# Expert tiles of 384 rows in place of 256, with first-layer blocks and turned rows in five shared PSUM banks

## The chip, the cores and the metric

One core of one Trainium2 chip runs the whole program. The metric is the device time in microseconds (us) of one execution. TensorE multiplies, ScalarE and VectorE read its results from PSUM, GpSimd (POOL in the profile) issues gathers and scatters, SyncE (SP) issues the other transfers.

## The reference

The input is x (4096 rows of 256) and a sparse 4096 x 4096 adjacency matrix.

```
x = x + attention(layernorm(x), adj)            # softmax over the few neighbours of each row
z = layernorm(x)
logits = z @ W_router                            # 8 experts
choose the two largest; combine = their softmax, renormalised to the two
for e in range(8):
    h = relu(z @ W1[e] + b1[e])                  # 256 -> 1024
    out += combine[:, e] * (h @ W2[e] + b2[e])   # 1024 -> 256
x = x + out
```

Every row goes to two of eight experts, so 8192 rows are to be multiplied, about 1024 for each expert. The attention stage is not touched by the change; the expert stage is.

## The kernel before

**Up to the experts.** The attention stage and the routing fill the first half of the span. Rows after attention stand in `x_all`; they are stored to `out` (L403), normalised, and scattered by POOL to `expert_in`, a DRAM buffer with a region for each expert. VectorE then turns the counts into a plan (L1073 to L1091): how many tiles each expert has, how many came before it, and for TensorE a packed word with full tiles and a possible half tile. The scatter of one last packed tile (L538, L540) is what the first load of rows waits for (L444).

**A tile.** `T` is 256 rows, `TS` is 2 parts of 128. An expert with n rows has ceil(n / 256) tiles; where at most 128 rows are left for the last one, TensorE runs it with one part (`tile(.., 1)`, L1470), while the other engines treat it as a full one. All values are split into a rounded high part and a low rest, so that three products give nearly full precision.

On TensorE (L1418 to L1459) a tile is: `first(hc)` for eight blocks of 128 hidden columns, six matmuls each with the tile's rows as moving columns, into one of four PSUM banks (`psH[:, hc % 4]`); `second(hc)`, three blocks behind (`LAG`), for each part one matmul of 512 columns and one of 256 into `psE`; and, after block 7, `rows_turned` for the next tile, four transposes into a bank of its own (`psX`). After the last `first` three `second` remain.

- ScalarE (L1662 on) evicts each block twice with relu and bias, to `h_f` (L1666) and rounded to `h_hi` (L1667), then `x_hi` of the next tile (L1652).
- VectorE (L1144 on) makes `h_lo = h_f - h_hi` (L1155). In the first two tiles of an expert it also splits the next expert's weights (L1137, L1142), in every second block. Ahead of block 4 it adds the previous tile's rows (`add_rows`, L1131), which needs `acc`, the old rows of `out`, gathered by POOL. After block 7 come `x_lo` (L1109) and `marks` (L1112), then `y_part` and `y_sum` (L1166, L1169) for the finished tile.
- POOL (L570 to L608) scatters the added rows of a tile (L586), one indirect transfer per part, then gathers the old rows for the next (L577). At a change of expert the gather waits until the scatters have landed (`after`, L575), since both experts may have the same row.
- SP (L434 to L472) loads each tile's rows once `x_in` is read, and the weights two experts ahead.

The loops over tiles have counts from the plan, read by each engine by `value_load`; on TensorE an expert is a loop over the full tiles and an `If` for the shorter one.

Of the kernel before, what the change touches and what calls it, by code (L numbers as in the profile page):

```python
# [23 lines left out]
F32 = mybir.dt.float32  # L24
F32R = mybir.dt.float32r
# [7 lines left out]
I32 = mybir.dt.int32  # L33
ALU = mybir.AluOpType
# [6 lines left out]
E = 8  # L41
# [18 lines left out]
T = 256  # L60
TS = T // P
MAX_TILES = 2 * N // T + E
# [10 lines left out]
def attention_and_experts(nc, x, adj, Wq, Wk, Wv, Wr, W1, b1, W2, b2, out):  # L73
# [11 lines left out]
    with ctx:  # L85
# [5 lines left out]
        x_all = sb("x_all", [P, NT, C], F32)  # L91
# [20 lines left out]
        tile_n = sb("tile_n", [1, MAX_TILES], I32)  # L112
# [46 lines left out]
        att = ExitStack()  # L159
        adj_even = sb("adj_even", [P, NT, GT * P], U8, att)  # L160
# [72 lines left out]
        first_rows = (z_flat[:, 4096:4096 + C], z_flat[:, 4096 + C:4096 + C + CX])  # L233
        more_rows_out = (xt[:], prod[:].rearrange("p k c -> p (k c)")[:, 0:CX])
        ffn = ExitStack()
        w1_raw = sb("w1_raw", [P, CC, H], F32, ffn)
# [6 lines left out]
        x_lo = sb("x_lo", [P, CC, T], F32R, ffn)  # L243
# [3 lines left out]
        h_hi = sb("h_hi", [P, HC, T], F32R, ffn)  # L247
        h_lo = sb("h_lo", [P, HC, T], F32R, ffn)
        y_out = sb("y_out", [P, TS, C], F32, ffn)
        y_part = sb("y_part", [P, TS, C], F32, ffn)  # L250
        y_sum = sb("y_sum", [P, TS, C], F32, ffn)
        acc = sb("acc", [P, TS, C], F32, ffn)
# [7 lines left out]
        psX = ps("psX", [P, 512], F32, ffnp)  # L260
        psH = ps("psH", [P, 4, 512], F32, ffnp)
# [109 lines left out]
        def _(sp):  # L371
# [58 lines left out]
            sp.wait_ge(attention_done, 1)  # L430
            load_weights(0, 0)
# [14 lines left out]
            def tiles(e, weights):  # L446
                count = sp.value_load(plan[0:1, 0, bass.ds(e, 1)], min_val=1, max_val=N // T)
# [27 lines left out]
        def _(pool):  # L475
# [14 lines left out]
            pool.iota(tile_n[:], pattern=[[1, MAX_TILES]], base=0, channel_multiplier=0).then_inc(route_consts, 1)  # L490
# [102 lines left out]
            def tiles(e, following):  # L593
                count = pool.value_load(plan[0:1, 0, bass.ds(e, 1)], min_val=1, max_val=N // T)
# [16 lines left out]
        def _(dve):  # L611
# [462 lines left out]
            link(dve.tensor_scalar(plan_i[:, 0], plan_f[:, 0], float(T - 1), None, ALU.add))  # L1074
            link(dve.tensor_scalar(plan_i[:, 1], plan_i[:, 0], T.bit_length() - 1, None, ALU.logical_shift_right))
            link(dve.tensor_copy(plan_f[:, 1], plan_i[:, 1]))
            link(dve.tensor_scalar(plan_f[:, 2], plan_f[:, 1], 1.0, None, ALU.max))
# [5 lines left out]
            link(dve.tensor_tensor(plan_f[:, 6], row_end[:, 1], iota_f[:, 1], ALU.subtract))  # L1083
            link(dve.scalar_tensor_tensor(plan_f[:, 7], plan_f[:, 2], float(T), plan_f[:, 6], ALU.mult, ALU.subtract))
            link(dve.tensor_scalar(plan_f[:, 7], plan_f[:, 7], float(P), None, ALU.is_ge))
            link(dve.tensor_tensor(plan_f[:, 8], plan_f[:, 2], plan_f[:, 7], ALU.subtract))
            link(dve.tensor_scalar(plan_f[:, 8], plan_f[:, 8], 1.0, None, ALU.max))
            link(dve.tensor_tensor(plan_f[:, 7], plan_f[:, 2], plan_f[:, 8], ALU.subtract))
            link(dve.scalar_tensor_tensor(plan_f[:, 8], plan_f[:, 8], 2.0, plan_f[:, 7], ALU.mult, ALU.add))
            link(dve.scalar_tensor_tensor(plan_f[:, 8], plan_f[:, 0], float(1 << PACK_B), plan_f[:, 8], ALU.mult, ALU.add))  # L1090
            dve.tensor_copy(plan[:, 5], plan_f[0:1, 8]).then_inc(planned, 1)  # L1091
            dve.memset(acc[:], 0.0).then_inc(acc_clear, 1)
# [14 lines left out]
            def rest_of_x(n):  # L1107
                dve.wait_ge(xh_ready, n + 1)
                dve.tensor_tensor(x_lo[:].rearrange("p k t -> p (k t)"), psX[:], x_hi[:].bitcast(F32).rearrange("p k t -> p (k t)"),  # L1109
                                  ALU.subtract).then_inc(xl_ready, 1)  # L1110
                wait_alone(dve, tok_taken, n + 1)
                dve.tensor_copy(marks[:], x_in[:, :, TOK:TOK + 2].bitcast(U32)).then_inc(marks_ready, 1)  # L1112
# [31 lines left out]
            def tile(n, e, split=None, first=False, alone=None):  # L1144
                for hc in range(HC):
                    if hc == HC // 2:
                        if not first:
                            add_rows(n)
                        gate_of(n, e)
                    splitting = split is not None and hc % 2 == 1  # L1150
                    c = (split or 0) * (SPLITS // 2) + hc // 2
                    if splitting:
                        next_weights_hi(e, c)
                    dve.wait_ge(hf_ready, n * HC + hc + 1 + 4)
                    dve.tensor_tensor(h_lo[:, hc, :], h_f[:, hc, :], h_hi[:, hc, :].bitcast(F32), ALU.subtract).then_inc(hl_ready, 1)  # L1155
                    if splitting:
                        next_weights_lo(e, c)
# [13 lines left out]
            def count_of(e):  # L1171
                return dve.value_load(plan[0:1, 0, e:e + 1], min_val=1, max_val=N // T)
# [20 lines left out]
        def _(pe):  # L1193
# [224 lines left out]
            def rows_turned(n):  # L1418
                wait_alone(pe, xin_loaded, n * 16 + 16)
                if not isinstance(n, int):  # L1420
                    wait_alone(pe, xl_ready, n)
                for q in range(TS):
                    for k in range(CC):
                        last = pe.transpose(psX[:, k * T + q * P:k * T + (q + 1) * P], x_in[:, q, k * P:(k + 1) * P], ident[:])  # L1424
                last.then_inc(x_ps, 1)
            rows_turned(0)

            def tile(n, b, parts):
# [4 lines left out]
                def first(hc):  # L1433
                    wait_alone(pe, hf_ready, n * HC + hc + 1)
                    m = slice(hc * P, (hc + 1) * P)
                    for k in range(CC):
                        pe.matmul(psH[:, hc % 4, cols], w1_hi[:, b, k, m], x_hi[:, k, cols], start=(k == 0), stop=False)  # L1437
                        pe.matmul(psH[:, hc % 4, cols], w1_hi[:, b, k, m], x_lo[:, k, cols], start=False, stop=False)  # L1438
                        last = pe.matmul(psH[:, hc % 4, cols], w1_lo[:, b, k, m], x_hi[:, k, cols], start=False, stop=(k == CC - 1))  # L1439
                    last.then_inc(h_ps, 1)  # L1440
# [20 lines left out]
            def tiles(e, b):  # L1461
                packed = pe.value_load(plan[0:1, 5, bass.ds(e, 1)], min_val=2, max_val=(MAX_TILES << PACK_B) + 2 * (N // T) + 1)
                before = pe.snap(packed >> PACK_B)
                full = pe.snap((packed >> 1) & ((1 << (PACK_B - 1)) - 1))
                half = pe.snap(packed & 1)
# [3 lines left out]
                with pe.If(half > 0):  # L1469
                    tile(before + full, b, 1)  # L1470
# [5 lines left out]
        def _(act):  # L1476
# [179 lines left out]
            def count_of(e):  # L1656
                return act.value_load(plan[0:1, 0, e:e + 1], min_val=1, max_val=N // T)
# [4 lines left out]
            def tile_of(n, e):  # L1662
                for hc in range(HC):
                    wait_alone(act, hl_ready, n * HC + hc + 1)
                    act.wait_ge(h_ps, n * HC + hc + 1)
                    act.activation(h_f[:, hc, :], psH[:, hc % 4, 0:T], ACT.Relu, bias=b1T[:, e * HC + hc:e * HC + hc + 1])  # L1666
                    act.activation(h_hi[:, hc, :], psH[:, hc % 4, 0:T], ACT.Relu, bias=b1T[:, e * HC + hc:e * HC + hc + 1]).then_inc(hf_ready, 1)  # L1667
# [31 lines left out]
```

## Time and profile before

| | |
|---|---|
| runs | 864.25, 864.40, 864.59 us; median 864.4 |
| profiled execution, span | 861.9 us |
| TensorE busy | 703.8 us (82%) |
| VectorE busy | 574.9 us (67%) |
| ScalarE busy | 455.0 us (53%) |
| POOL busy | 425.2 us (49%) |

The profile comes from an execution of its own. The span goes from its first instruction to its last one; its own device time isn't listed, so the span is set beside the median of the three runs, 2.5 us above it. Matmuls overlap in the array, and the mean duration of one is longer than the distance between the starts of two; distances are read from the timeline.

### The profile page before, as it was taken

Reading aid. Unit: us, or ns where it says so; the run is one execution under the profiler, and the core shown is the slowest. Engines: PE = TensorE matmul, PEld = TensorE weight load, DVE = VectorE, ACT = ScalarE, POOL = GpSimd, SP = SyncE. Lnnn points to the kernel's source line nnn. Section 1 sums busy time; section 2 is a strip of 40 time slices with the busy share of each in tenths; the row PEclk is TensorE's granted clock in tenths of the full one; section 3 lists DMA queues with packets and bytes.
Section 4 is the critical chain, followed back from the end, with each engine's and each line's share of the span. In section 5 each row is a group of like instructions: output and inputs, shape, how many; then the busy total and the mean of one; then the engine's idle time right before and its main releaser. Section 6 shows DMA issues by size and latency. Waiting matters only on the chain.

```text
span 861.9 us, 22858 instructions
## 1 busy us (share of the span) xinstructions
PE 703.8 (82%) x6398; PEld 639.6 (74%) x6399; DVE 574.9 (67%) x2058; ACT 455.0 (53%) x1286; POOL 425.2 (49%) x482
## 2 busy tenths in 40 slices
PE   2549999999987814351999999999999999999994
PEld 1448888888876514351898998888989889898993
DVE  8746766667877789146666857668576766766554
ACT  2636555566556305312656566555655566566563
POOL 2077777777760387775144434343334334344443
PEclk9999999999998855565899999999999999999997
DMA  9885255533121123568432331422333142122121
GB/s 294 264 214 127 61 131 145 136 96 74 42 83 49 37 80 102 172 210 276 152 122 65 95 117 50 159 71 96 121 107 122 49 156 73 51 73 62 52 66 34
DMA packets 89587, 96.73 MB, mean 112 GB/s; under 512 B 10427, under 2 KB 78533, under 8 KB 89404
## 3 DMA queue, kind: packets, MB, share of 16 engines
q1 hardware_dynamic: 70860, 61.46, 24.2%
q0 software_dynamic: 18672, 34.66, 12.8%
q8 instruction: 20, 0.33, 0.2%
q14 instruction: 35, 0.29, 0.1%
HBM read 82.25 MB, written 30.33 MB: 131 GB/s over the span
## 4 chain that ended last, share of the span: by engine, by line
PE 57%; issue 12%; DMA 8%; POOL 8%; DVE 8%; ACT 4%; SPq 1%; POOLq 1%; DVEq 1%; ACTq 0%
PE psE L1448 10%; PE psY L1252 9%; PE psH L1437 5%; PE psH L1439 5%; PE psH L1438 5%; DMA acc<-out,tok_next 5%; PE psE L1450 5%; PE psQ L1262 4%; PE psQ L1241 4%; POOL expert_in L530 3%; PE codes L1215 3%; PE psT L1224 2%; POOL out L586 2%; PE psX L1424 2%; POOL nbr L513 1%
## 5 line engine op out<-in xcount | busy, mean ns | idle before, releaser
L1666 ACT ACTIVATE z_all<-psH,b1T 128x256 f32<-128x256 f32 x296 | 142.3, 481 | 161.9 <-PE psH L1439 161.9
L1448 PE MATMUL psE<-w_parts,h_hi 128*128 128x512 f32 x552 | 209.7, 406 | 2.9 <-DVE h_lo L1155 2.3
L502 POOL DMA_INDIRECT nbr<-xn_rows,idx x160 | 164.4, 1028 | 83.8 <-issue 81.0
L1155 DVE TENSOR_TENSOR h_lo<-z_all,h_hi 128x256 fp32r<-128x256 f32 x296 | 122.4, 423 | 83.5 <-ACT h_hi L1667 83.0
L1437 PE MATMUL psH<-x_hi,w_hi 128*128 128x256 f32 (+1 forms) x592 | 166.3, 281 | 11.0 <-issue 6.5
L1439 PE MATMUL psH<-x_hi,w_lo 128*128 128x256 f32 (+1 forms) x592 | 166.0, 280 | 0.0
L1438 PE MATMUL psH<-x_lo,w_hi 128*128 128x256 f32 (+1 forms) x592 | 165.8, 280 | 0.0
L1450 PE MATMUL psE<-w_parts,h_lo 128*128 128x256 f32 x552 | 154.9, 281 | 0.0
L1667 ACT ACTIVATE h_hi<-psH,b1T 128x256 fp32r<-128x256 f32 x296 | 141.8, 479 | 0.0
L586 POOL DMA_INDIRECT out<-y_out,tok_now x74 | 76.9, 1039 | 114.3 <-DVE y_out L1131 98.3
L1437 PEld LDWEIGHTS psH<-x_hi,w_hi 128*128 128x128 f32 x592 | 112.4, 190 | 22.5 <-issue 14.9
L1448 PEld LDWEIGHTS psE<-w_parts,h_hi 128*128 128x128 f32 x552 | 103.8, 188 | 20.3 <-issue 5.0
L1439 PEld LDWEIGHTS psH<-x_hi,w_lo 128*128 128x128 f32 x592 | 112.5, 190 | 0.0
L1438 PEld LDWEIGHTS psH<-x_lo,w_hi 128*128 128x128 f32 x592 | 112.5, 190 | 0.0
L1450 PEld LDWEIGHTS psE<-w_parts,h_lo 128*128 128x128 f32 x552 | 104.3, 189 | 0.0
L577 POOL DMA_INDIRECT acc<-out,tok_next x74 | 77.3, 1045 | 48.2 <-POOL tok_next L572 33.5
L530 POOL DMA_INDIRECT expert_in<-late,pos x64 | 67.6, 1056 | 57.6 <-DVE pos L1018 38.7
L700 DVE CUSTOM_DVE_ANT_0 prod<-q_sb,nbr 128x256 f32<-128x256 f32 x160 | 58.2, 422 | 54.0 <-DMA nbr<-xn_rows,idx 28.7
L1252 PEld LDWEIGHTS psY<-diag,nbr 128*128 128x128 f32 x640 | 81.3, 201 | 7.1 <-ACT diag L1517 5.2
L1252 PE MATMUL psY<-diag,nbr 128*128 128x128 f32 x640 | 81.2, 285 | 5.1 <-ACT diag L1517 5.1
L582 POOL COPY tok_now<-tok_next 128x2 uint32<-128x2 uint32 x37 | 8.3, 223 | 102.4 <-DMA acc<-out,tok_next 102.4
L1241 PE MATMUL psQ<-wqk,xT 128*128 128x256 f32 x128 | 38.1, 422 | 17.8 <-ACT xT L1528 17.8
(335 smaller groups left out, 1173.5 us busy)
## 6 DMA issues: line engine op xcount, KB each, us to landing
w_raw<-in_L_ffn_W SPq DMA_DIRECT2D x16, 1024.0 KB, 5.5
x_in<-expert_in SPq DMA_DIRECT2D x38, 260.0 KB
adj_even<-in_adj SPq DMA_DIRECT2D x4, 2048.0 KB
late<-in_adj SPq DMA_DIRECT2D x4, 2048.0 KB
x_all<-in_x SPq DMA_DIRECT2D x4, 1024.0 KB, 9.0
xn_rows<-z_all SPq DMA_DIRECT2D x4, 1024.0 KB
out<-x_all SPq DMA_DIRECT2D x4, 1024.0 KB
expert_in<-pad_row SPq DMA_DIRECT2D x8, 390.0 KB, 5.2
```

The lines of the kernel that those rows point to most:

```text
L502: pool.indirect_dma_start(nbr[:, u * K + k, :], None, xn_rows, bass.IndirectOffsetOnAxis(ap=idx[:, u, k:k + 1], axis=0), bounds_check=ROW0 ...
L530: pool.indirect_dma_start(expert_in, bass.IndirectOffsetOnAxis(ap=pos[:, b, c, u:u + 1], axis=0), xg[:, b, u, :], None, bounds_check=E * R ...
L586: pool.indirect_dma_start(out, bass.IndirectOffsetOnAxis(ap=tok_now[:, q:q + 1], axis=0), y_out[:, q, :], None, bounds_check=N - 1, oob_is ...
L1155: dve.tensor_tensor(h_lo[:, hc, :], h_f[:, hc, :], h_hi[:, hc, :].bitcast(F32), ALU.subtract).then_inc(hl_ready, 1)
L1252: last = pe.matmul(psY[:, c * P:(c + 1) * P], nbr[:, u * K + k, c * P:(c + 1) * P], diag[:, u % 2 * K + k, :], start=(k == 0), stop=(k == ...
L1437: pe.matmul(psH[:, hc % 4, cols], w1_hi[:, b, k, m], x_hi[:, k, cols], start=(k == 0), stop=False)
L1438: pe.matmul(psH[:, hc % 4, cols], w1_hi[:, b, k, m], x_lo[:, k, cols], start=False, stop=False)
L1439: last = pe.matmul(psH[:, hc % 4, cols], w1_lo[:, b, k, m], x_hi[:, k, cols], start=False, stop=(k == CC - 1))
L1448: pe.matmul(psE[:, q, :], h_hi[:, hc, m], w2_parts[:, b, hc].rearrange("p s c -> p (s c)"), start=(hc == 0), stop=False)
L1450: last = pe.matmul(psE[:, q, 0:C], h_lo[:, hc, m], w2_parts[:, b, hc, 0, :], start=False, stop=(hc == HC - 1))
L1666: act.activation(h_f[:, hc, :], psH[:, hc % 4, 0:T], ACT.Relu, bias=b1T[:, e * HC + hc:e * HC + hc + 1])
L1667: act.activation(h_hi[:, hc, :], psH[:, hc % 4, 0:T], ACT.Relu, bias=b1T[:, e * HC + hc:e * HC + hc + 1]).then_inc(hf_ready, 1)
```

## The change

The tile is 384 rows, three parts. An expert with p parts of 128 rows (at least three) has ceil(p / 3) tiles; where p leaves a rest of one or two, TensorE runs the last tile with two parts. The six turned quarters of the next tile go to banks 3 and 4 of a ring of five, which the first layer's blocks use too. `psE` grows to three banks. To make room, `x_all` is released after attention, and the weights' first load and the clearing of `acc` wait until its rows are stored.

```diff
-T = 256
+T = 384
 TS = T // P
-MAX_TILES = 2 * N // T + E
+RING = 5
+XS = RING - CC
+MAX_COUNT = -(-N // T)
+MAX_TILES = (2 * N + E * (T - 1)) // T
+THIRD_B = 9
+THIRD = -(-(1 << THIRD_B) // TS)
...
-        x_all = sb("x_all", [P, NT, C], F32)
...
+        x_all = sb("x_all", [P, NT, C], F32, att)
...
-        psX = ps("psX", [P, 512], F32, ffnp)
-        psH = ps("psH", [P, 4, 512], F32, ffnp)
+        psH = ps("psH", [P, RING, 512], F32, ffnp)
+        psX = psH[:, XS:RING, 0:T]
         psE = ps("psE", [P, TS, 512], F32, ffnp)
...
             sp.wait_ge(attention_done, 1)
+            sp.wait_ge(x2_stored, 16 * (NT // QT))
             load_weights(0, 0)
...
+            link(dve.tensor_scalar(plan_i[:, 0], plan_f[:, 0], float(P - 1), None, ALU.add))
+            link(dve.tensor_scalar(plan_i[:, 1], plan_i[:, 0], P.bit_length() - 1, None, ALU.logical_shift_right))
+            link(dve.tensor_scalar(plan_f[:, 1], plan_i[:, 1], float(TS), None, ALU.max))
+            link(dve.tensor_scalar(plan_i[:, 0], plan_f[:, 1], float(TS - 1), float(THIRD), ALU.add, ALU.mult))
+            dve.tensor_scalar(plan_i[:, 1], plan_f[:, 1], float(THIRD), None, ALU.mult)
+            link(dve.tensor_scalar(plan_i[:, 0], plan_i[:, 0], THIRD_B, None, ALU.logical_shift_right))
+            link(dve.tensor_scalar(plan_i[:, 1], plan_i[:, 1], THIRD_B, None, ALU.logical_shift_right))
...
+            link(dve.tensor_tensor(plan_f[:, 7], plan_f[:, 1], plan_i[:, 1], ALU.add))
+            link(dve.scalar_tensor_tensor(plan_f[:, 8], plan_f[:, 0], float(1 << PACK_B), plan_f[:, 7], ALU.mult, ALU.add))
             dve.tensor_copy(plan[:, 5], plan_f[0:1, 8]).then_inc(planned, 1)
+            dve.wait_ge(x2_stored, 16 * (NT // QT))
             dve.memset(acc[:], 0.0).then_inc(acc_clear, 1)
...
-                    dve.wait_ge(hf_ready, n * HC + hc + 1 + 4)
+                    dve.wait_ge(hf_ready, n * HC + hc + 1 + HC)
...
                 wait_alone(pe, xin_loaded, n * 16 + 16)
-                if not isinstance(n, int):
-                    wait_alone(pe, xl_ready, n)
+                wait_alone(pe, hf_ready, n * HC + RING)
                 for q in range(TS):
                     for k in range(CC):
-                        last = pe.transpose(psX[:, k * T + q * P:k * T + (q + 1) * P], x_in[:, q, k * P:(k + 1) * P], ident[:])
+                        last = pe.transpose(psX[:, k, q * P:(q + 1) * P], x_in[:, q, k * P:(k + 1) * P], ident[:])
...
                 def first(hc):
-                    wait_alone(pe, hf_ready, n * HC + hc + 1)
+                    if hc < XS:
+                        wait_alone(pe, hf_ready, n * HC + hc + 1 + RING)
+                    elif hc >= RING:
+                        wait_alone(pe, hf_ready, n * HC + hc + 1 + HC - RING)
                     m = slice(hc * P, (hc + 1) * P)
                     for k in range(CC):
-                        pe.matmul(psH[:, hc % 4, cols], w1_hi[:, b, k, m], x_hi[:, k, cols], start=(k == 0), stop=False)
+                        pe.matmul(psH[:, hc % RING, cols], w1_hi[:, b, k, m], x_hi[:, k, cols], start=(k == 0), stop=False)
...
-                full = pe.snap((packed >> 1) & ((1 << (PACK_B - 1)) - 1))
-                half = pe.snap(packed & 1)
+                full = pe.snap((packed >> 2) & ((1 << (PACK_B - 2)) - 1))
+                rest = pe.snap(packed & 3)
                 wait_alone(pe, w_split, e * SPLITS + SPLITS)
                 with pe.Fori(0, full) as i:
                     tile(before + i, b, TS)
-                with pe.If(half > 0):
-                    tile(before + full, b, 1)
+                with pe.If(rest > 0):
+                    tile(before + full, b, TS - 1)
...
-            act.sem_inc(hf_ready, 4)
+            act.sem_inc(hf_ready, HC)
```

The other edits carry the new sizes: `psH[:, hc % RING]` for `psH[:, hc % 4]`, `x_hi` and `x_lo` in the shape of `psX`, the bounds of the counts, and a new order of the buffers in memory.

## Rows read from the trace of the kernel before

**Rows 1.** expert stage, TensorE's groups by shape: line, engine, operation, names, shapes, count | busy us, mean ns

```profile
L1437 PE MATMUL psH<-x_hi,w_hi 128*128 128x256 f32 x512 | 145.6, 284 | 11.0 <-issue 6.5 <-DVE x_lo L1109 4.5
...
L1437 PE MATMUL psH<-x_hi,w_hi 128*128 128x128 f32 x80 | 20.7, 258 | 0.0
```

**Rows 2.** L1437 by stretch, one per expert: from:to, us, busy (count), clock, DMA share, GB/s

```profile
409.00:469.50 60.50, 23.05 (x80) 0.95 0.36 118
...
528.00:577.80 49.80, 18.14 (x64) 1.00 0.30 97
```

**Rows 3.** timeline of TensorE in a full tile: start us, us, engine, line, operation

```profile
607.61 0.40 PE L1448 MATMUL psE<-w_parts,h_hi 128*128 128x512 f32 x1
...
607.85 0.28 PE L1450 MATMUL psE<-w_parts,h_lo 128*128 128x256 f32 x1
607.97 0.28 PE L1437 MATMUL psH<-x_hi,w_hi 128*128 128x256 f32 x1
```

**Rows 4.** timeline of TensorE: first matmul, turned rows, last matmul

```profile
411.07 0.55 PE L1437 MATMUL psH<-x_hi,w_hi 128*128 128x256 f32 x1 [1.74 <-DVE x_lo L1109]
...
457.52 0.60 PE L1424 MATMUL psX<-ident,x_in 128*128 128x128 f32 x4
...
479.40 0.60 PE L1424 MATMUL psX<-ident,x_in 128*128 128x128 f32 x4
...
802.55 0.60 PE L1424 MATMUL psX<-ident,x_in 128*128 128x128 f32 x4
...
814.23 0.60 PE L1424 MATMUL psX<-ident,x_in 128*128 128x128 f32 x4
...
848.83 0.28 PE L1450 MATMUL psE<-w_parts,h_lo 128*128 128x256 f32 x1
```

**Rows 5.** timeline of the weight loads at two changes of expert; in brackets the idle time before

```profile
470.15 0.19 PEld L1437 LDWEIGHTS psH<-x_hi,w_hi 128*128 128x128 f32 x1 [1.45 <-issue]
...
529.12 0.19 PEld L1437 LDWEIGHTS psH<-x_hi,w_hi 128*128 128x128 f32 x1 [1.93 <-issue]
```

**Rows 6.** busy time of PE, PEld, DVE, ACT, POOL, then clock: the rise

```profile
413.00:415.00 2.00, 2.00 (x12) 2.00 (x12) 1.00 (x3) 1.47 (x4) 1.07 (x2) 0.53 0.86 286
```

**Rows 7.** waits of the weight loads, expert stage: us in total, times, longest

```profile
PEld psH L1437 <- issue: 14.9, 13, 2.1
...
PEld psE L1448 <- issue: 5.0, 12, 0.7
```

**Rows 8.** groups of ScalarE and VectorE, expert stage

```profile
L1666 ACT ACTIVATE z_all<-psH,b1T 128x256 f32<-128x256 f32 x296 | 142.3, 481 | 161.9 <-PE psH L1439 161.9
...
L1155 DVE TENSOR_TENSOR h_lo<-z_all,h_hi 128x256 fp32r<-128x256 f32 x296 | 122.4, 423 | 83.5 <-ACT h_hi L1667 83.0 <-issue 0.3
...
L1109 DVE TENSOR_TENSOR x_lo<-psX,x_hi 128x512 fp32r<-128x512 f32 x38 | 26.1, 687 | 15.7 <-ACT x_hi L1652 15.7
```

**Rows 9.** timeline of VectorE, y_out around a change of expert

```profile
534.29 0.87 DVE L1131 SCALAR_TENSOR_TENSOR y_out<-y_sum,gate,acc 128x256 f32<-128x256 f32 x2
...
547.34 0.89 DVE L1131 SCALAR_TENSOR_TENSOR y_out<-y_sum,gate,acc 128x256 f32<-128x256 f32 x2 [0.83 <-DMA acc<-out,tok_next]
```

**Rows 10.** timeline of VectorE and POOL at the end

```profile
844.74 0.88 DVE L1131 SCALAR_TENSOR_TENSOR y_out<-y_sum,gate,acc 128x256 f32<-128x256 f32 x2 [0.28 <-issue]
...
850.00 0.74 DVE L1169 TENSOR_TENSOR y_sum<-psE,y_part 128x256 f32<-128x256 f32 x2
...
853.69 0.88 DVE L1131 SCALAR_TENSOR_TENSOR y_out<-y_sum,gate,acc 128x256 f32<-128x256 f32 x2 [2.94 <-DMA acc<-out,tok_next]
...
855.10 1.01 POOL L586 DMA_INDIRECT out<-y_out,tok_now  x1 [1.70 <-DVE y_out L1131]
...
856.42 0.99 POOL L586 DMA_INDIRECT out<-y_out,tok_now  x1 [0.31 <-issue]
```

**Rows 11.** timeline of the DMA queue of SyncE: store of x, weights' load

```profile
358.25 0.37 SPq L403 DMA_DIRECT2D out<-x_all  x1
...
392.08 1.38 SPq L407 DMA_DIRECT2D w_raw<-in_L_ffn_W  x2
```

More of the change, by code:

```diff
@@ L111, in attention_and_experts @@
         plan_f = sb("plan_f", [P, 9, E], F32)
-        tile_n = sb("tile_n", [1, MAX_TILES], I32)
+        tile_n = sb("tile_n", [1, NT], I32)
         plan_i = sb("plan_i", [P, 2, E], I32)
@@ L230, in attention_and_experts @@
         att.close()
-        first_rows = (z_flat[:, 4096:4096 + C], z_flat[:, 4096 + C:4096 + C + CX])
+        first_rows = (z_flat[:, 5120:5120 + C], z_flat[:, 5120 + C:5120 + C + CX])
         more_rows_out = (xt[:], prod[:].rearrange("p k c -> p (k c)")[:, 0:CX])
         ffn = ExitStack()
+        h_hi = sb("h_hi", [P, HC, T], F32R, ffn)
+        h_lo = sb("h_lo", [P, HC, T], F32R, ffn)
+        y_out = sb("y_out", [P, TS, C], F32, ffn)
+        acc = sb("acc", [P, TS, C], F32, ffn)
+        x_lo = sb("x_lo", [P, CC, T], F32R, ffn)
         w1_raw = sb("w1_raw", [P, CC, H], F32, ffn)
@@ L242, in attention_and_experts @@
         x_hi = sb("x_hi", [P, CC, T], F32R, ffn)
-        x_lo = sb("x_lo", [P, CC, T], F32R, ffn)
         h_f = z_all[:].rearrange("p t c -> p (t c)")[:, 0:HC * T].rearrange("p (k t) -> p k t", t=T)
         b2_rows = z_all[:].rearrange("p t c -> p (t c)")[:, HC * T:HC * T + E * C].rearrange("p (e c) -> p e c", c=C)
-        h_hi = sb("h_hi", [P, HC, T], F32R, ffn)
-        h_lo = sb("h_lo", [P, HC, T], F32R, ffn)
-        y_out = sb("y_out", [P, TS, C], F32, ffn)
         y_part = sb("y_part", [P, TS, C], F32, ffn)
         y_sum = sb("y_sum", [P, TS, C], F32, ffn)
-        acc = sb("acc", [P, TS, C], F32, ffn)
         marks = sb("marks", [P, TS, 2], U32, ffn)
@@ L446, in tiles @@
             def tiles(e, weights):
-                count = sp.value_load(plan[0:1, 0, bass.ds(e, 1)], min_val=1, max_val=N // T)
+                count = sp.value_load(plan[0:1, 0, bass.ds(e, 1)], min_val=1, max_val=MAX_COUNT)
                 before = 0
@@ L489, in _ @@
             pool.iota(tok_i[:], pattern=[[P, NT]], base=0, channel_multiplier=1).then_inc(route_consts, 1)
-            pool.iota(tile_n[:], pattern=[[1, MAX_TILES]], base=0, channel_multiplier=0).then_inc(route_consts, 1)
+            pool.iota(tile_n[:], pattern=[[1, NT]], base=0, channel_multiplier=0).then_inc(route_consts, 1)
             pool.wait_ge(zeroed, 2)
@@ L593, in tiles @@
             def tiles(e, following):
-                count = pool.value_load(plan[0:1, 0, bass.ds(e, 1)], min_val=1, max_val=N // T)
+                count = pool.value_load(plan[0:1, 0, bass.ds(e, 1)], min_val=1, max_val=MAX_COUNT)
                 before = pool.value_load(plan[0:1, 1, bass.ds(e, 1)], min_val=0, max_val=MAX_TILES)
@@ L1073, in _ @@
             link(dve.tensor_tensor(plan_f[:, 0], row_end[:, 1], iota_f[:, 1, :], ALU.subtract))
[L1074 to L1077, printed above, removed]
+            link(dve.tensor_scalar(plan_i[:, 0], plan_f[:, 0], float(P - 1), None, ALU.add))
[5 more added lines that the diff above has]
+            link(dve.tensor_scalar(plan_i[:, 1], plan_i[:, 1], THIRD_B, None, ALU.logical_shift_right))
+            link(dve.tensor_copy(plan_f[:, 2], plan_i[:, 0]))
             link(dve.tensor_tensor_scan(plan_f[:, 3], ones[:, 0:E], plan_f[:, 2], 0.0, ALU.mult, ALU.add))
@@ L1108, in rest_of_x @@
                 dve.wait_ge(xh_ready, n + 1)
-                dve.tensor_tensor(x_lo[:].rearrange("p k t -> p (k t)"), psX[:], x_hi[:].bitcast(F32).rearrange("p k t -> p (k t)"),
-                                  ALU.subtract).then_inc(xl_ready, 1)
+                dve.tensor_tensor(x_lo[:], psX, x_hi[:].bitcast(F32), ALU.subtract).then_inc(xl_ready, 1)
                 wait_alone(dve, tok_taken, n + 1)
@@ L1171, in count_of @@
             def count_of(e):
-                return dve.value_load(plan[0:1, 0, e:e + 1], min_val=1, max_val=N // T)
+                return dve.value_load(plan[0:1, 0, e:e + 1], min_val=1, max_val=MAX_COUNT)
             def before_of(e):
@@ L1433, in first @@
                 def first(hc):
-                    wait_alone(pe, hf_ready, n * HC + hc + 1)
+                    if hc < XS:
+                        wait_alone(pe, hf_ready, n * HC + hc + 1 + RING)
+                    elif hc >= RING:
+                        wait_alone(pe, hf_ready, n * HC + hc + 1 + HC - RING)
                     m = slice(hc * P, (hc + 1) * P)
                     for k in range(CC):
-                        pe.matmul(psH[:, hc % 4, cols], w1_hi[:, b, k, m], x_hi[:, k, cols], start=(k == 0), stop=False)
-                        pe.matmul(psH[:, hc % 4, cols], w1_hi[:, b, k, m], x_lo[:, k, cols], start=False, stop=False)
-                        last = pe.matmul(psH[:, hc % 4, cols], w1_lo[:, b, k, m], x_hi[:, k, cols], start=False, stop=(k == CC - 1))
+                        pe.matmul(psH[:, hc % RING, cols], w1_hi[:, b, k, m], x_hi[:, k, cols], start=(k == 0), stop=False)
+                        pe.matmul(psH[:, hc % RING, cols], w1_hi[:, b, k, m], x_lo[:, k, cols], start=False, stop=False)
+                        last = pe.matmul(psH[:, hc % RING, cols], w1_lo[:, b, k, m], x_hi[:, k, cols], start=False, stop=(k == CC - 1))
                     last.then_inc(h_ps, 1)
@@ L1461, in tiles @@
             def tiles(e, b):
[L1462 removed]
+                packed = pe.value_load(plan[0:1, 5, bass.ds(e, 1)], min_val=TS + 1, max_val=(MAX_TILES << PACK_B) + N // P + MAX_COUNT)
                 before = pe.snap(packed >> PACK_B)
[L1464 to L1465 removed]
+                full = pe.snap((packed >> 2) & ((1 << (PACK_B - 2)) - 1))
+                rest = pe.snap(packed & 3)
                 wait_alone(pe, w_split, e * SPLITS + SPLITS)
@@ L1651, in part_of_x @@
                 act.wait_ge(x_ps, n + 1 + 1)
-                act.copy(x_hi[:].rearrange("p k t -> p (k t)"), psX[:]).then_inc(xh_ready, 1)
+                act.copy(x_hi[:], psX).then_inc(xh_ready, 1)
                 act.activation(less_exp[:], x_in[:, :, LESS], ACT.Exp).then_inc(less_ready, 1)
@@ L1656, in count_of @@
             def count_of(e):
-                return act.value_load(plan[0:1, 0, e:e + 1], min_val=1, max_val=N // T)
+                return act.value_load(plan[0:1, 0, e:e + 1], min_val=1, max_val=MAX_COUNT)
             def before_of(e):
@@ L1665, in tile_of @@
                     act.wait_ge(h_ps, n * HC + hc + 1)
-                    act.activation(h_f[:, hc, :], psH[:, hc % 4, 0:T], ACT.Relu, bias=b1T[:, e * HC + hc:e * HC + hc + 1])
-                    act.activation(h_hi[:, hc, :], psH[:, hc % 4, 0:T], ACT.Relu, bias=b1T[:, e * HC + hc:e * HC + hc + 1]).then_inc(hf_ready, 1)
+                    act.activation(h_f[:, hc, :], psH[:, hc % RING, 0:T], ACT.Relu, bias=b1T[:, e * HC + hc:e * HC + hc + 1])
+                    act.activation(h_hi[:, hc, :], psH[:, hc % RING, 0:T], ACT.Relu, bias=b1T[:, e * HC + hc:e * HC + hc + 1]).then_inc(hf_ready, 1)
                 part_of_x(n + 1)
```

8 lines of the change are left out of this document (removed).

## The prediction

> **What bounds the kernel now.** I read the page's engine table first (TensorE has the largest share), then the groups of instructions of the expert stage. The first layer's matmuls come in two widths, 512 of L1437 at 256 columns and 80 at 128 [rows 1]; a tile issues 16 of them, so there are 32 tiles of 256 rows and 5 tiles of 128 rows, 69 parts of 128 rows in all. The table by expert has five stretches with x80 (five tiles) and three with x64 (four tiles) [rows 2]: with five half tiles, five experts have 9 parts and three (the third, fourth and fifth) have 8. Next the timeline of TensorE. In a full tile a matmul of 512 columns is followed 0.24 us later, one of 256 columns 0.12 us later [rows 3]. The turned rows mark the tiles: 802.55 to 814.23 is 11.68 us [rows 4], and this is 48 x 0.117 (first layer) + 16 x 0.352 (a pair of the second layer, 512 and 256 columns) + 4 x 0.11 (transposes) = 5.62 + 5.63 + 0.44 = 11.69. So in a tile without stall nothing but TensorE counts. A full and a half tile together, 457.52 to 479.40, take 21.88 us [rows 4], and in them the weight load stands idle for 1.45 us ahead of 470.15 [rows 5], 1.33 of it more than the usual distance; the half tile is 21.88 - 1.33 - 11.69 = 8.86 us, and without its second layer (8 x 0.352) and transposes its 48 first-layer matmuls cost 5.6 us, as much as at 256 columns. That is what the half tiles waste.
>
> From the first matmul at 411.07 to the end of the last at 849.11 [rows 4] are 438.0 us. Work: 32 x 11.69 + 5 x 8.86 = 418.4. The other 19.6 are accounted for: 1.9 for the half clock until about 414.9 [rows 6]; 12.8 of weight-load idle before the first layer (14.9 less the 2.1 at the very start) and 5.0 before the second [rows 7]. Of the 12.8, 10.1 lie at the seven changes of expert (1.45, 1.93, 1.00, 1.39, 1.00, 1.9 and 1.45; the first two are [rows 5]), 2.7 at five other tile starts.
>
> **The change part by part.**
>
> Tiles. An expert of 9 parts becomes three full tiles, one of 8 parts two full and a last one with two parts: 21 tiles of 384 and 3 whose TensorE work is 256 wide, 24 in place of 37. The parts multiplied stay 69, so the second layer keeps its 552 pairs. A first-layer matmul of 384 columns is not in the trace. From below: its array time if the excess over columns at the 2.4 GHz level (0.107 for 256, so 0.010) stays constant, 0.160 + 0.010 = 0.170. From above: the excess of the 512 wide one (0.235 - 0.213 = 0.022), 0.182. Half way between the rows at 256 and 512 is 0.175, and I take that.
> A full tile is then 48 x 0.175 + 24 x 0.352 + 6 x 0.11 = 8.40 + 8.45 + 0.66 = 17.51 us; the one of two parts 5.62 + 5.63 + 0.66 = 11.91. Sum 21 x 17.51 + 3 x 11.91 = 403.4, against 418.4: 15.0 us less. Nearly all of it (14.0) is the five half-empty columns' worth of first layer, 5 x 2.81; a full part costs 5.84 in either tile. With 0.170 the sum is 5.0 lower, with 0.182 it is 7.1 higher.
> The Trainium skill, in "TensorE: Matmul & The Clock Gate", section "Back-to-back issue gap", gives N / 2.4 + 2.5 ns, which would be an estimated 0.1625 us for 384. The rows here, 0.117 and 0.24, lie above it, so I leave it to a rival.
>
> Evictions and splits. ScalarE evicts a block twice at 481 ns, VectorE makes h_lo in 423 ns, and x_lo with 512 columns takes 687 [rows 8], so 1.03 ns per further column. At 384: two evictions at most 2 x 0.61 and h_lo 0.56 per block, against a TensorE block time of 6 x 0.175 + 3 x 0.352 = 2.11. Both engines had 1.0 and 0.42 against 1.41; all this stays beside TensorE. In a tile that also splits the next weights VectorE now has 8 x 0.56 + 4 x 1.15 (a difference at x_lo's 0.69 and a cast, estimated at two thirds of it) + x_lo 0.95 + nine operations of 0.45 on y + 0.7 for the gate = 14.8 us in 17.5, where before it had 8 x 0.42 + 4.6 + 0.69 + 6 x 0.45 + 0.7 = 12.1 in 11.7. It was over, and this is what the five idle tile starts and part of the 5.0 us show; with cover of 2.7 us it goes. Were that cover gone, the price is the old one, 7.7 us. In the tile of two parts ScalarE and VectorE still work on 384 columns, at 2 x 0.61 beside 1.41 per block: little is left, and I allow 0.3 us for each of the three, 1.0 in all.
>
> Five shared banks. A first-layer block waits for the eviction five blocks back in place of four, which is looser. Rows are turned after block 7, into the banks of blocks 3 and 4, evicted long before (the wait is for five evictions). New is that blocks 3 and 4 can't start before x_lo is read out, but all blocks wait for x_lo anyway. Behind the turning lie three second-layer steps: 3 x 1.06 = 3.2 us in place of 2.1, for x_hi (some 0.8) and x_lo (0.95) on queues that also hold the last eviction: cover 1 us. Nothing added.
>
> The adding of rows. POOL's round trip (y_out, scatters, gathers of acc, y_out again) takes 534.29 to 547.34 = 13.05 us around a change of expert [rows 9], more than a tile, and VectorE waits there, ahead of its h_lo for block 4; that is the rest of the 5.0 us. With one scatter and one gather more at a pitch of 1.32 [rows 10] it is 15.7 us in a tile of 17.5, if the landing stays. So that stall goes too, with 1.8 us to spare.
>
> Changes of expert stay: the instruction order at them is the same (loop end, a branch, one value load). Full ones 1.00 and 1.39, those after a shorter last tile 1.45 and 1.93; now four experts that have a successor end full and three do not: 9.6 us.
>
> Start. The x_in load is half as large again (0.3, an estimate), two more transposes at the half clock (twice 2 x 0.11, so 0.4), x_hi and x_lo 0.25 us each: 1.2 to 1.3 us later. The half clock then costs its 1.9 us as before. The planning chain on VectorE is two operations shorter, hidden by the row scatters that x_in waits for. The added wait for the stored x rows costs nothing: the last store is issued at 358.25, the weights' load at 392.08 [rows 11]. Bounds of the start: 0 to 3.
>
> End. Now the last gather lands late, y_sum is done at 850.74 and y_out starts at 853.69, 8.95 us after the y_out before it [rows 10]. The new last tile is a full one: y_out of the tile before it starts after four blocks, some 11 us ahead of TensorE's end, and the trip of 8.95 + 2.64 = 11.6 lands before y_sum is made. Then from TensorE's end 1.63 (to the end of y_sum as now) + 0.7 (two more operations) + 1.41 (853.69 to 855.10) + 2.64 to the third scatter + 5.48 from the last scatter's start to the span's end = 11.9 us, against 12.8.
>
> Sum: work 403.4, overhead 1.9 + 9.6 + 1.0 = 12.5, together 415.9. Last matmul at 411.07 + 1.3 + 415.9 = 828.3, span 840.2, which is 21.7 less than 861.9. The runs' median of 864.4 lies 2.5 above the span; I keep that: **842.7**.
>
> **Rivals.**
> (a) The waits on VectorE and POOL don't go: gain only from the half tiles. 864.4 - 15 + 1.3 = 850.7. For: POOL's and VectorE's order is unchanged. Against: the slack above.
> (b) The round trip becomes the period. If the landing grows by as much as the issue does, the trip is 13.05 + 5.3 = 18.4 us, 0.9 over a tile in some 14 tiles: 842.7 + 12.6 = 855.3. For it is VectorE's wait of 0.83 us for acc [rows 9]; against, that TensorE runs three blocks ahead of h_lo.
> (c) The page's rule holds for width 384: 1008 matmuls x 0.0125 = 12.6 less: 830.1.
> (d) Slower than before: a matmul of 384 columns takes what 512 take. Place: the 1008 first-layer matmuls. Price: 0.235 - 0.175 = 0.060 each, 60 us: 903 (842.7 + 60.5). It decides from 0.175 + 21.7 / 1008 = 0.197 us each. For it: 128 columns cost as much as 256, so time does not follow columns everywhere. Against: below 256 a floor explains that, and 512 is just twice 256.
>
> **How the numbers follow.** Forecast 0.72 (838 to 849 by the bounds of the matmul and the start), (a) 0.12, (b) 0.07, (c) 0.04, (d) 0.05. The range takes in (a) and half of what lies between it and (b): 836 to 852. A change below 0.2% (1.7 us) can't be told from none. Faster 0.94, within 0.2% 0.01, slower 0.05.
>
> **What would show it.** In the changed kernel: first-layer matmuls starting every 0.17 to 0.18 us; turned rows 17.5 us apart; 24 tiles; the stage from first to last matmul near 416 us; no idle before the second layer, and seven idle spots of 1.0 to 1.9 us before the first; VectorE's waits on acc gone from where h_lo follows; the first scatter of the last tile 4 us after TensorE's end. A pitch over 0.182, or tile distances above 18 us with VectorE waiting for acc, would make the prediction wrong.

## The result and the profile after

The changed kernel takes 835.6 us (835.2 to 837.0, four runs) beside 864.3 us before; the ratio is 0.9665, with a 95% interval of 0.9651 to 0.9679. Its profiled execution has a span of 833.6 us. The forecast was 842.7, with a range from 836 to 852: the direction held, and the time lies 0.4 us below the range. As the account below shows, the changes of expert were put far too high and the tiles and the end a little too high; the start was put too low, and this hid part of the miss.

TensorE's groups in the expert stage (line, engine, operation, names, shapes, count, busy us, mean ns of one, idle time before):

```profile
L1443 PE MATMUL psH<-x_hi,w_hi 128*128 128x384 f32 x336 | 114.2, 340 | 3.0 <-DVE x_lo L1114 2.2 <-issue 0.5
...
L1443 PE MATMUL psH<-x_hi,w_hi 128*128 128x256 f32 x48 | 13.4, 279 | 0.0
```

336 / 16 = 21 full tiles and 48 / 16 = 3 shorter ones, as counted from [rows 2]; before it was 512 and 80 in [rows 1]. The timeline of TensorE (start, us), some first-layer matmuls of a full tile, then the turned rows of two neighbouring tiles:

```profile
440.14 0.34 PE L1445 MATMUL psH<-x_hi,w_lo 128*128 128x384 f32 x1
440.32 0.34 PE L1443 MATMUL psH<-x_hi,w_hi 128*128 128x384 f32 x1
440.50 0.34 PE L1444 MATMUL psH<-x_lo,w_hi 128*128 128x384 f32 x1
...
432.89 0.60 PE L1427 MATMUL psH<-ident,x_in 128*128 128x128 f32 x4
...
450.28 0.49 PE L1427 MATMUL psH<-ident,x_in 128*128 128x128 f32 x3
```

A matmul of 384 columns starts every 0.17 to 0.18 us, and a full tile takes 17.39 us (450.28 - 432.89) where a tile of 256 rows took 11.68 [rows 4]: 5.80 us per part against 5.84. Full tiles hardly gained. This distance is the same to 0.02 us in most full tiles, also in most of those in which VectorE splits weights.

What the weight loads waited for, the whole expert stage (in total, times, longest), and the loads at three of the seven changes of expert:

```profile
PEld psH L1443 <- issue: 4.5, 5, 2.6
...
523.79 0.19 PEld L1443 LDWEIGHTS psH<-x_hi,w_hi 128*128 128x128 f32 x1 [0.32 <-issue]
...
618.70 0.19 PEld L1443 LDWEIGHTS psH<-x_hi,w_hi 128*128 128x128 f32 x1 [0.77 <-issue]
...
770.34 0.19 PEld L1443 LDWEIGHTS psH<-x_hi,w_hi 128*128 128x128 f32 x1
```

Against [rows 7] the 5.0 us before the second layer are gone altogether, and of 14.9 us before the first layer 4.5 are left, 2.6 of them at the very start. Of the three loads, the first two are at changes where the loop over pairs of experts turns back: 0.32 after a full tile, and 0.77 after a shorter one, where [rows 5] has 1.93. At 770.34, a change after a full tile without that turn, there is no idle; in the kernel before it was 1.00. The changes of expert, put at 9.6 us, cost 1.9.

The start, on the queues of POOL and SyncE (the empty rows behind each expert's rows are `expert_in<-pad_row`; the other rows are POOL's last scatter, and the load of the first tile):

```profile
378.59 12.76 SPq L426 DMA_DIRECT2D expert_in<-pad_row  x8
...
403.83 0.97 POOL L544 DMA_INDIRECT expert_in<-z_all,pos_p  x1 [5.43 <-issue]
...
409.70 0.37 SPq L444 DMA_DIRECT2D x_in<-expert_in  x1
...
expert_in<-pad_row SPq DMA_DIRECT2D x8, 520.0 KB, 6.9
```

The same in the kernel before:

```profile
399.55 0.97 POOL L538 DMA_INDIRECT expert_in<-z_all,pos_p  x1 [1.36 <-issue]
...
expert_in<-pad_row SPq DMA_DIRECT2D x8, 390.0 KB, 5.2
```

There the first tile was loaded at 405.43. Now POOL stands still for 5.43 us, and the first first-layer matmul comes at 416.81 in place of 411.07 [rows 4].

The end, on VectorE and POOL:

```profile
822.51 0.27 PE L1456 MATMUL psE<-w_parts,h_lo 128*128 128x256 f32 x1
...
822.13 1.12 DVE L1170 TENSOR_TENSOR y_part<-psE,z_all 128x256 f32<-128x256 f32 x3 [0.57 <-PE psE L1456]
...
823.17 1.07 DVE L1173 TENSOR_TENSOR y_sum<-psE,y_part 128x256 f32<-128x256 f32 x3
824.29 1.28 DVE L1135 SCALAR_TENSOR_TENSOR y_out<-y_sum,gate,acc 128x256 f32<-128x256 f32 x3
...
825.69 1.03 POOL L592 DMA_INDIRECT out<-y_out,tok_now  x1 [2.11 <-DVE y_out L1135]
```

VectorE's first operation on y starts 0.7 us ahead of TensorE's end. In both kernels the result of each part is released by itself; in the kernel before, VectorE was still busy with x_lo and marks and started 0.2 us behind TensorE's end. Now y_out follows y_sum at once; in [rows 10] it waited 2.94 us for the old rows. The first scatter comes 2.9 us after TensorE's end, not 4.

### The profile page after: what moved, and what is told of

It reads as the page before. It is cut to its first block, busy times and chain, and to the rows that moved or that the text cites. A ratio compares the mean times of both kernels' runs of the same rounds, so it can differ in the third digit from the quotient of the medians.

```text
span 833.6 us, 19659 instructions
## 1 busy us (share of the span) xinstructions
PE 683.7 (82%) x5772; PEld 623.9 (75%) x5773; DVE 548.1 (66%) x1868; ACT 415.7 (50%) x1052; POOL 419.6 (50%) x452
## 4 chain that ended last, share of the span: by engine, by line
PE 74%; issue 7%; POOL 6%; DVE 5%; ACT 4%; DMA 3%; SPq 1%; POOLq 0%; DVEq 0%; ACTq 0%
PE psE L1454 15%; PE psY L1256 9%; PE psH L1443 8%; PE psH L1444 8%; PE psH L1445 8%; PE psE L1456 8%; PE psQ L1266 4%; PE psQ L1245 4%; POOL expert_in L536 4%; PE codes L1219 3%; PE psT L1228 3%; PE psH L1427 2%; POOL nbr L519 1%; PE psL L1356 1%; ACT xT L1534 1%
## 5 line engine op out<-in xcount | busy, mean ns | idle before, releaser
L1672 ACT ACTIVATE z_all<-psH,b1T 128x384 f32<-128x384 f32 x192 | 112.1, 584 | 166.7 <-PE psH L1445 166.7
L1159 DVE TENSOR_TENSOR h_lo<-z_all,h_hi 128x384 fp32r<-128x384 f32 x192 | 106.6, 558 | 101.1 <-ACT h_hi L1673 96.8
L1443 PE MATMUL psH<-x_hi,w_hi 128*128 128x384 f32 (+1 forms) x384 | 127.6, 332 | 3.0 <-DVE x_lo L1114 2.2
L1444 PE MATMUL psH<-x_lo,w_hi 128*128 128x384 f32 (+1 forms) x384 | 127.6, 332 | 0.0
L1445 PE MATMUL psH<-x_hi,w_lo 128*128 128x384 f32 (+1 forms) x384 | 127.2, 331 | 0.0
L1673 ACT ACTIVATE h_hi<-psH,b1T 128x384 fp32r<-128x384 f32 x192 | 110.8, 577 | 0.0
L1443 PEld LDWEIGHTS psH<-x_hi,w_hi 128*128 128x128 f32 x384 | 72.9, 190 | 9.7 <-issue 4.5
L1444 PEld LDWEIGHTS psH<-x_lo,w_hi 128*128 128x128 f32 x384 | 73.1, 190 | 0.0
L1445 PEld LDWEIGHTS psH<-x_hi,w_lo 128*128 128x128 f32 x384 | 72.8, 190 | 0.0
L1523 ACT ACTIVATE diag<-ident,p 128x128 f32<-128x128 f32 x160 | 50.3, 389 | 1.0
```

Source lines behind the costliest of these rows:

```text
L1443: pe.matmul(psH[:, hc % RING, cols], w1_hi[:, b, k, m], x_hi[:, k, cols], start=(k == 0), stop=False)
L1444: pe.matmul(psH[:, hc % RING, cols], w1_hi[:, b, k, m], x_lo[:, k, cols], start=False, stop=False)
L1445: last = pe.matmul(psH[:, hc % RING, cols], w1_lo[:, b, k, m], x_hi[:, k, cols], start=False, stop=(k == CC - 1))
L1672: act.activation(h_f[:, hc, :], psH[:, hc % RING, 0:T], ACT.Relu, bias=b1T[:, e * HC + hc:e * HC + hc + 1])
L1673: act.activation(h_hi[:, hc, :], psH[:, hc % RING, 0:T], ACT.Relu, bias=b1T[:, e * HC + hc:e * HC + hc + 1]).then_inc(hf_ready, 1)
```

## The experiments

Two things had to be settled: why the changes of expert became nearly free, and why the start moved by 5.7 us. Then the parts of the sum that came out right were tried too, since terms can be right by accident. From each kernel's own trace, "the stage" below is the time from the first first-layer matmul to the end of the last matmul: 438.0 us before, 406.0 after.

**The lag of the second layer, in the new kernel.**

```diff
-            LAG = 3
+            LAG = 2
```

> The new kernel with the second layer two blocks behind the first in place of three (LAG 2). Theory A (cover): at a change of expert TensorE's first matmul can't start before a fixed time after the last h_lo of the old expert (2.6 us, or 3.0 us where the loop over expert pairs turns back; 1.9 and 2.3 after a shorter last tile), and it is idle for what the second-layer work still queued does not cover. With a lag of 2 that work shrinks by one step of 1.06 us (0.70 in a shorter tile): idle of about 0.7 us at a full change, 1.1 where the loop turns back, 1.0 to 1.5 after a shorter tile; in all 6 to 7 us more than the new kernel, 842. Distance from h_lo to first matmul unchanged. Theory B (the changes became free because the new tile loop's branches are other instructions): no change at the expert changes, 835 to 836. Both: between tiles of one expert x_lo is ready some 0.1 us before or after it is needed, up to 0.1 us a tile.

Measured: 857.5 us, ratio to before 0.9918 (0.9901 to 0.9936), so 22 us slower than the new kernel and not 6 to 7. At the changes theory A held: the idle time is back, and at a change like the old one TensorE's first matmul comes the same time after the last h_lo. VectorE and TensorE at the change from the seventh to the eighth expert, this kernel:

```profile
788.30 0.56 DVE L1159 TENSOR_TENSOR h_lo<-z_all,h_hi 128x384 fp32r<-128x384 f32 x1 [1.53 <-ACT h_hi L1673]
...
791.49 0.41 PE L1443 MATMUL psH<-x_hi,w_hi 128*128 128x384 f32 x1 [0.52 <-issue]
```

h_lo ends at 788.86, the matmul starts 2.63 us later. The change at 578 us of the kernel before also goes from an even expert to an odd one, after a full tile:

```profile
575.42 0.42 DVE L1155 TENSOR_TENSOR h_lo<-z_all,h_hi 128x256 fp32r<-128x256 f32 x1 [0.98 <-ACT h_hi L1667]
...
578.47 0.36 PE L1437 MATMUL psH<-x_hi,w_hi 128*128 128x256 f32 x1 [0.71 <-issue]
```

h_lo ends at 575.84, and 2.63 us later the matmul starts, again. In the new kernel the change at 770 us is of this kind:

```profile
766.90 0.56 DVE L1159 TENSOR_TENSOR h_lo<-z_all,h_hi 128x384 fp32r<-128x384 f32 x1 [1.53 <-ACT h_hi L1673]
...
770.45 0.34 PE L1443 MATMUL psH<-x_hi,w_hi 128*128 128x384 f32 x1
```

The distance is 2.99 us, without idle: the work still queued is longer than the 2.63 us that are needed. After a shorter last tile, which runs behind a branch (the `If`) and not in the loop, the distance is 1.90 us (at one change 1.92) in all three kernels, and 2.3 to 2.4 where the loop over pairs also turns back. With the lag of two the weight loads' idle was 0.7 to 1.1 us longer at every change than in the new kernel, 6.0 us in all, as theory A had it. The other 16 us were not expected: the distance of turned rows is 18.0 us in full tiles in place of 17.4. With two steps behind the turning, x_lo is late at every tile (the first matmul comes 0.4 us after its end, at ordinary tile starts too), and second-layer steps find h_lo late. The waits of this kernel's weight loads:

```profile
PEld psH L1443 <- issue: 17.3, 24, 2.6
...
PEld psE L1454 <- issue: 10.3, 26, 0.9
```

Idle spots before the first layer went from 5 to 24, one for each tile, and those before the second layer from none to 26.

**The lag one step longer, in the old kernel.** By a second edit, turning the rows then also waits for the h_lo that the fifth step would have waited for, since the gate's inputs are reused behind it.

```diff
-            LAG = 3
+            LAG = 4
...
                     if hc == HC:
+                        wait_alone(pe, hl_ready, n * HC + 5 + HC)
                         rows_turned(n + 1)
```

> The old kernel (256 rows) with the second layer four blocks behind the first (LAG 4); the turning of rows waits for the same h_lo as before. Theory A (cover): one more second-layer step is queued at a change of expert, 0.70 us after a full tile and 0.35 after a half one; the idle times of 1.00, 1.39 and 1.01 become 0.3, 0.7 and 0.3, those of 1.45, 1.93, 1.9, 1.46 become 0.35 less: 3.5 us. The waits before the second layer and at tiles that split weights shrink too, by up to 4 us. In all 857 to 861. Theory B: the changes of expert keep their idle times; 862 to 864 with the other waits shrunk.

Measured: 862.5 us, ratio 0.9969 (0.9959 to 0.9979), 2.8 us faster than before on the same chip (865.3). By the time alone this is what theory B had named, so the trace has to decide. The change at 578 us of the old kernel, here:

```profile
576.18 0.42 DVE L1155 TENSOR_TENSOR h_lo<-z_all,h_hi 128x256 fp32r<-128x256 f32 x1 [0.98 <-ACT h_hi L1668]
...
579.22 0.19 PEld L1437 LDWEIGHTS psH<-x_hi,w_hi 128*128 128x128 f32 x1 [0.30 <-issue]
```

h_lo ends at 576.60, the first matmul starts at 579.25, 2.65 us later, and the idle is 0.30 us where it was 1.00. The other changes lost 0.7 us after full tiles and 0.3 to 0.5 after half ones, 3.9 us in all where theory A had 3.5. The waits ahead of the second layer are gone, but 11.7 us of new idle stand in 16 places ahead of the turned rows, where the wait was added, and so the stage shrank only from 438.0 to 436.4 us. With this and the run before it, theory B falls: the branches are the old ones, and the idle shrinks or grows with the work queued.

**Fewer empty rows, in the new kernel.** The buffer of an expert keeps its size. 384 rows cover these counts; in general T + P are needed, since a packed tile can still add up to 128 rows behind the empty ones' start.

```diff
-PAD = T + P
+PAD = T
```

> The new kernel with 384 empty rows written behind each expert's rows in place of 512 (the amount of the old kernel; enough for these counts, not for any). Theory: the new kernel's expert stage starts late because POOL's last scatter waits for these writes, eight of 520 KB in place of 390 KB, and the weights' first load queues behind them; the start of the last scatter goes back from 403.8 to about 399.6, the first matmul from 416.8 to 412.4, the time from 835.6 to 831.2. Rival (the start is late because of the larger load of rows and the new wait for the stored rows ahead of the weights): no change.

Measured: 832.4 us, ratio 0.9629 (0.9611 to 0.9647) against 0.9665 for the new kernel; the intervals touch, and the traces decide. The last scatter starts at 398.24, after an idle of 0.75 us in place of 5.43, and the first matmul at 411.95 (416.81 with 512 empty rows), 4.9 us earlier, and the stage is 406.3 us, nearly unchanged. The later start is the empty rows' doing.

**More empty rows, in the old kernel.**

```diff
-PAD = T + P
+PAD = T + 2 * P
```

> The old kernel with 512 empty rows written behind each expert's rows in place of 384, the amount of the new kernel, and nothing else. Theory: the last scatter and the weights' first load wait for 1 MB more of writes; the first matmul goes from 411.1 to 415 to 416 and the time from 864.4 to 868 to 869. Rival (the later start of the new kernel comes from something else): no change.

Measured: 868.1 us, ratio 1.0059 (1.0045 to 1.0073), 4.7 us slower than before on the same chip (863.4). POOL and TensorE in this kernel:

```profile
403.08 0.97 POOL L538 DMA_INDIRECT expert_in<-z_all,pos_p  x1 [5.22 <-issue]
...
414.30 0.55 PE L1437 MATMUL psH<-x_hi,w_hi 128*128 128x256 f32 x1 [1.74 <-DVE x_lo L1109]
```

POOL's idle of 5.22 us is that of the new kernel (5.43), and the first matmul is 3.2 us later than in [rows 4], somewhat less than the 4 to 5 expected. The first matmul itself varies from trace to trace: in the four traces of the old kernel with 384 empty rows it comes at 410.6 to 412.9 us. POOL's idle separates the two sizes clearly: 0.5 to 1.4 us in the six traces with 384 empty rows, 5.2 to 5.6 in the five with 512. Of the 5.7 us by which the new kernel starts later than [rows 4], 4.3 lie ahead of the last scatter (403.83 against 399.55); the other 1.5 lie between the scatter and the first matmul, where the longer load, turning and splitting had been put at 1.3.

**The half tiles run as full ones, in the old kernel.**

```diff
-                    tile(before + full, b, 1)
+                    tile(before + full, b, TS)
```

> The old kernel with TensorE treating the five half tiles as full ones (same result, more work). Theory: a first-layer matmul of 128 columns costs as much as one of 256, so only the second layer's 5 x 8 x 0.352 = 14.1 us are added, less some 1.8 us of idle at the four changes that follow a half tile and then follow a full one: 876 to 877. Rival (first-layer time follows the columns, and the half tiles wasted nothing): 5 x 5.6 = 28 us added, 890.

Measured: 871.9 us, ratio 1.0081 (1.0066 to 1.0097), 7 us slower, on the side of the theory and below its number. The stage grew by 9.5 us, from 438.0 to 447.5. The second layer's 14.1 us are in it. The idle at the four changes behind these tiles fell by 1.2 us each, not by 0.45: such a tile still runs behind the branch, the distance from h_lo stays 1.90 (2.3 where the loop turns back), and a full tile leaves more work queued. 14.1 - 4.7 = 9.4. At the end 2.8 us are won, since in the longer last tile VectorE waits 0.66 us for the old rows in place of 2.94: the span ends 10.0 us after TensorE in place of 12.8. The rival's 28 us are out of reach. The first layer of a half tile had cost nearly as much as that of a full one.

**One more wait in POOL's round trip, in both kernels.**

```diff
-                        rows_of_tile(before + i, False)
+                        rows_of_tile(before + i, True)
```

> The new kernel with one cost added to POOL's round trip: within an expert too, the gather of the next tile's old rows waits until the scatters of the last tile have landed, 2.3 us of landing and about 1 us around it for each of the 16 tiles that don't follow a change of expert. Theory (the round trip has slack in a tile of 17.4 us: POOL waits for y_out 4.5 us a tile on average): the wait is absorbed, at most 2 us more in all, 835 to 838. Rival (the round trip still sets the pace where weights are split): 16 x 3.3 = 53 us at most, and 10 us or more if only the splitting tiles feel it.

> The old kernel with the same added wait, for its 29 tiles that don't follow a change of expert. Theory: the trip was 13.0 us beside weight splitting and 9 elsewhere in a tile of 11.7, so the wait is paid nearly in full beside the splitting tiles (7 x 3.3) and by some 0.5 us in the other 22: 864.4 + 23 + 11 = about 890 to 905. Rival (the old round trip wasn't a bound): within 3 us of 864.

Measured: 835.4 us in the new kernel, ratio 0.9669 (0.9654 to 0.9684), the same as without; 867.8 in the old one, ratio 1.0041 (1.0026 to 1.0056), 3.7 us slower: far from 890, and just above the 3 us of the rival. The waits of POOL and VectorE, first in the new kernel:

```profile
POOL acc L583 <- DMA out<-y_out,tok_now: 34.1, 16, 2.2
```

and in the old one:

```profile
POOL acc L577 <- DMA out<-y_out,tok_now: 59.1, 28, 2.7
...
DVE y_out L1131 <- DMA acc<-out,tok_next: 38.2, 26, 4.2
```

The wait was there, 34.1 and 59.1 us in all. The new kernel swallows its 34.1 us without a trace: VectorE never waits for acc in it. In the old one VectorE waited 38.2 us for acc where it had waited 21.0, and little of the added 17 reached TensorE: the stage grew by 2.0 us and the end by 1.2. That the round trip was longer than a tile [rows 9] is true, but its price for TensorE was small.

**The shared banks undone, in the new kernel.**

```diff
-RING = 5
-XS = RING - CC
+RING = 3
+XS = RING
...
-        psX = psH[:, XS:RING, 0:T]
+        psXb = ps("psXb", [P, CC, 512], F32, ffnp)
+        psX = psXb[:, :, 0:T]
...
-                wait_alone(pe, hf_ready, n * HC + RING)
+                if not isinstance(n, int):
+                    wait_alone(pe, xl_ready, n)
...
-                        wait_alone(pe, hf_ready, n * HC + hc + 1 + RING)
+                        wait_alone(pe, hf_ready, n * HC + (HC - 2, HC - 1, HC - 3)[hc] + 1)
```

> The new kernel with the sharing of banks undone: the turned rows have two banks of their own, and the first layer's blocks a ring of three. Theory (the depth of the ring doesn't bind: a block's two evictions take 0.95 us against 2.11 of TensorE per block, and only the first four blocks of a tile come at 1.05 us each): 835 to 837, less than 1 us of waits where block 3 needs block 0's bank. Rival (five banks are what removed TensorE's waits): the 5 us before the second layer and some 3 us at tile starts come back, 840 or more.

Measured: 835.9 us, ratio 0.9669 (0.9654 to 0.9683), the same time as with shared banks. Its full tiles take 17.39 to 17.43 us. A ring of three and two banks for the turned rows do as well; sharing them neither costs nor gives.

**Both findings together.** The new kernel, the second layer four blocks behind, with 384 empty rows and, in a second version, 256.

```diff
-PAD = T + P
+PAD = T            # 2 * P in the second version
...
-            LAG = 3
+            LAG = 4
...
                     if hc == HC:
+                        wait_alone(pe, hl_ready, n * HC + 5 + HC)
                         rows_turned(n + 1)
```

> The new kernel with the second layer four blocks behind and 384 empty rows behind each expert's rows. Theory: the run with 256 empty rows started no earlier than the one with 384 (first matmul 413.0 against 412.0), so below 384 the padding no longer sets the start; the stage from first to last matmul is 404.9 us as with four blocks before, against 406.3 with three. 830.5 to 832. Rival (fewer empty rows do help and the start only varied): 0.5 to 2 us above the run with 256.

> The new kernel with the second layer four blocks behind and 256 empty rows behind each expert's rows (enough for these counts). Theory: the padding takes the first matmul from 416.8 to about 411 or a little earlier, since half the bytes of the new kernel's are written (5 to 6 us); the lag covers the 1.5 us of idle left at changes of expert and costs nothing else: 828 to 830. Rival for the lag: turning rows ahead of four steps in place of three changes nothing, and the gain is that of the padding alone, 830 to 831.

Measured: 830.8 us with 384 (ratio 0.9632, 0.9618 to 0.9646) and 831.7 with 256 (0.9624, 0.9608 to 0.9640). The two can't be told apart: the gain ends at 384, where POOL's last scatter no longer waits long (an idle of 0.48 us, and 0.30 with 256). The stage is 405.1 and 404.9 us against 406.3 with a lag of three, and no idle is left at the changes, so the lag gives some 1.3 us in the trace, which the ratios (0.9629 with a lag of three) don't resolve. Both are faster than the changed kernel by about 0.4%, as long as the counts allow the shorter padding.

## Why the prediction failed, step by step

The sum, term by term, against the trace after. The predicted span was 840.2, the measured one 833.6.

- **Tile counts and the half tiles' waste**: held. 21 and 3 tiles; the run with full last tiles confirms that a half tile's first layer cost nearly what a full one's did.
- **A matmul of 384 columns**: 0.175 predicted, 0.174 measured, and the tile 17.39 for 17.51. Over 21 tiles 2.5 us less. The tile of two parts took 12.1 us for 11.91 and an allowance of 0.3.
- **Waits of VectorE and POOL (7.7 us)**: gone as forecast. POOL's part in them was smaller than its round trip made it look, as the added wait in the old kernel shows.
- **"Changes of expert stay: the instruction order at them is the same"**: this step failed, and is the largest miss, 1.9 us for 9.6. The order is the same, but the idle time isn't a property of the order alone. From the last h_lo to the next expert's first matmul TensorE needs 2.6 us after a tile of the loop and 1.9 after one behind the branch, and some 0.4 more where the loop over pairs turns back; what shows as idle is what the queued second-layer steps leave uncovered. Three steps are 2.1 us in a tile of 256 rows and 3.2 in one of 384. The prediction had both numbers, for x_lo's cover, and did not use them here. What fills these times (loop end, branch, value load, waits) was not taken apart, so that part of the mechanism is argued only.
- **The start**: 1.3 us predicted, 5.7 measured. The longer load, turning and splitting, put at 1.3, took 1.5. The step looked at one transfer that grows with the tile and put another at nothing: the empty rows, whose constant is T + P in a line that the diff doesn't show. POOL's last scatter waits for them to land and came 4.3 us later.
- **The end**: 11.9 us predicted, 10.8 measured; VectorE overlaps its first operation with TensorE's last matmuls.

So -2.5 (tiles), -7.7 (changes), +4.4 (start) and -1.1 (end) make -6.9 on 840.2, or 833.3, within 0.3 us of the span. That the time came so near the range is in part luck: without the overlooked padding the miss would have been 11 us. Rivals (a) and (b) are ruled out by the tile distance of 17.39 us, and so is (d). Rival (c) needed 0.1625 us from start to start at 384 columns; the trace has 0.17 to 0.18, so it is ruled out too. The Trainium skill, in "TensorE: Matmul & The Clock Gate", section "Back-to-back issue gap", gives N / 2.4 + 2.5 ns for a single matmul by itself, an estimated 0.1625 us for 384 columns; these matmuls, each with a weight load of its own, lie above it.

## What to carry to other kernels

Idle time at the end of a loop should be read as a distance from the last thing the engine waited for, less the work already queued; a change that lengthens the queued work makes it vanish without touching a branch. Where a tile size changes, search every constant derived from it, also in lines that the diff leaves alone, for transfers ahead of the stage. A chain between engines that is longer than a tile isn't yet a price: add a known wait to it and see how much reaches the engine that bounds.

## What the runs showed of the hardware

- At a granted clock of 1.00, matmuls of 128 columns cost nearly as much as those of 256 (0.11 and 0.12 us from start to start), 384 columns 0.174, 512 columns 0.233. Cutting the moving side from 256 columns to 128 saved next to nothing here.
- Between the end of an expert's last h_lo and the first matmul behind loop end, branch and value load lay 2.63 to 2.65 us (once 2.73), in both kernels' form of tile, where queued work did not cover it and the loop over pairs did not turn back. Behind the branch of the shorter tile it was 1.90 to 1.92 with lags of two and three.
- Eight DRAM writes of 520 KB in place of 390 KB landed in 6.9 to 7.3 us in place of 5.0 to 5.4 (medians of each trace), and the scatter that waits for all eight then left POOL idle for 5.2 to 5.6 us in place of 0.5 to 1.4. Writes of 260 KB (3.8 us, idle 0.30) gained little more.
